# Block-wise context and maximum passes, and scaling, normalization and copies moved between engines, in a decoder kernel

## The diff under test

Context passes: the loops over groups of four blocks are written out as pipelines over single blocks; each engine interleaves block n with later steps of blocks n-1 to n-3. Maxima of the first product: ScalarE scales the fused tensor block by block, VectorE rounds each block between the maxima of earlier ones, and the maxima go to separate columns that one reduction joins. Merge: the factor of the second quantization is folded into the scale and bias of the ReLU, so VectorE only rounds; GpSimd adds the output bias to the residual ahead of time and writes the result back to X; ScalarE normalizes, as scale times value plus an offset that VectorE computes. Expert weights: loaded at the start of the block that takes the maximum of the fused tensor, and scaled and split by GpSimd during the maxima pass, into a buffer (`SH`) that the keys and values held before. Output: TensorE adds the residual through an identity product into the bank of the transposes, GpSimd instead of ScalarE copies the input, VectorE takes the statistics from the bank, ScalarE normalizes, and four blocks instead of two are in flight. Most removed lines are left out of the diff, since they stand in the kernel above.

```diff
+ROUNDS, EXPERTS = 4, 4
+WSCALE = 256.0
+def expert_weights(SH):
+    n = EXPERTS * FFN
+    flat = SH[:, :]
+    half = flat[:, 2 * n:4 * n].bitcast(F16)
+    full = [flat[:, 0:n], flat[:, n:2 * n]]
+    high = [half[:, 0:n], half[:, n:2 * n]]
+    low = [half[:, 2 * n:3 * n], half[:, 3 * n:4 * n]]
+    return full, high, low
...
+        KV = [SH[:, l * B * H // 2:(l + 1) * B * H // 2].rearrange("p (b d) -> p b d", b=B) for l in range(2)]
...
+                    def scaled(n):
+                        if n >= 4:
+                            dve.wait_ge(t_ps if transposed else m_ps, n - 3)
+                        dve.tensor_scalar(r32[0:src_rows, n % 4, 0:cols].rearrange("p (b d) -> p b d", b=NB),
+                                          src[0:src_rows, n * NB:(n + 1) * NB, :],
+                                          qi[0:src_rows, q:q + 1], MAGIC, ALU.mult, ALU.add).then_inc(r_ok, 1)
+                    def rounded(n):
+                        dve.wait_ge(r_ok, n + 1)
+                        dve.tensor_scalar(qb[0:src_rows, n % 4, 0:cols], r32[0:src_rows, n % 4, 0:cols], MAGIC, 127.0,
+                                          ALU.subtract, ALU.min).then_inc(q_ok, 1)
+                    for n in range(NBLK + 1):
+                        if n < NBLK:
+                            scaled(n)
+                        if n >= 1:
+                            rounded(n - 1)
...
+                    for n in range(NBLK + 2):
+                        if n < NBLK and transposed:
+                            columns(n)
+                        if n >= 2:
+                            product(n - 2)
...
+                    for n in range(NBLK + 2):
+                        if n < NBLK and transposed:
+                            columns(n)
+                        if n >= 2:
+                            result(n - 2)
...
+                    for l in range(2):
+                        last = dve.tensor_tensor(KV[l][0:CTX, n * NB:(n + 1) * NB, :], KB[0:CTX, n % 4, l, :, :],
+                                                 att_all[0:CTX, l, :].rearrange("p (a d) -> p a d", a=1)
+                                                 .to_broadcast([CTX, NB, H // 2]), ALU.add)
+                    last.then_inc(kv_ok, 1)
+                for n in range(NBLK + 3):
+                    if n < NBLK:
+                        scaled(n)
+                    if 1 <= n <= NBLK:
+                        rounded(n - 1)
+                    if n >= 3:
+                        values(n - 3)
...
+        fetched, parts = sem("fetched"), sem("parts")
+        full, high, low = expert_weights(SH)
         with nc.Block() as block:
+            @block.sync
+            def _(sp):
+                sp.dma_start(full[0].rearrange("p (e f) -> p e f", e=EXPERTS), dr["W1"].rearrange("e h f -> h e f"))\
+                    .then_inc(fetched, 16)
+                sp.dma_start(full[1].rearrange("p (e c h) -> p e c h", e=EXPERTS, c=OC),
+                             dr["W2"].rearrange("e (c p) h -> p e c h", p=P)).then_inc(fetched, 16)
             amax(block, 4, FUALL[:, :].rearrange("p (b s) -> p b s", b=B), w=(5,), more=(avg[:, :],))
...
         with nc.Block() as block:
+            @block.gpsimd
+            def _(pool):
+                pool.wait_ge(fetched, 32)
+                for w in full:
+                    pool.tensor_scalar(w, w, WSCALE, 1.0, ALU.mult, ALU.mult).then_inc(parts, 1)
+                pool.wait_ge(parts, 2)
+                for w, hi in zip(full, high):
+                    pool.tensor_copy(hi, w).then_inc(parts, 1)
+                pool.wait_ge(parts, 4)
+                for w, hi, lo in zip(full, high, low):
+                    pool.tensor_tensor(lo, w, hi, ALU.subtract).then_inc(parts, 1)
+                pool.wait_ge(parts, 6)
+            @block.scalar
+            def _(act):
+                act.wait_ge(quant, 2)
+                for n in range(NBLK):
+                    at = slice(n * TOK, (n + 1) * TOK)
+                    act.activation(FUALL[:, at], FUALL[:, at], ACT.Identity, bias=magic[:, :], scale=qi[:, 4:5])\
+                        .then_inc(f_scaled, 1)
...
             @block.vector
             def _(dve):
...
+                dve.memset(magic[:, :], MAGIC).then_inc(quant, 1)
                 dve.tensor_scalar(qavg32[:, :], avg[:, :], qi[:, 4:5], MAGIC, ALU.mult, ALU.add).then_inc(quant, 1)
...
+                dve.wait_ge(quant, 2)
                 dve.tensor_scalar(qavg[:, :], qavg32[:, :], MAGIC, 127.0, ALU.subtract, ALU.min).then_inc(quant, 1)
...
+                rounded(0)
+                rounded(1)
+                for n in range(NBLK):
+                    for oc in range(OC):
+                        k = n * OC + oc
+                        dve.wait_ge(h_ps, k + 1)
+                        dve.reduce_max(hall[:, k:k + 1], bk[k % 8][:, :], AX_X).then_inc(h_red, 1)
+                    if n + 2 < NBLK:
+                        rounded(n + 2)
+                dve.wait_ge(h_red, NBLK * OC)
+                dve.tensor_reduce(HM[:, :], hall[:, :].rearrange("p (i n) -> p n i", n=2 * OC), AX_X, ALU.max)\
+                    .then_inc(quant, 1)
...
-                        hidden(pe, i * 2 + n // OC, n % OC, bk[n][:, :]).then_inc(h_ps.sem, 1)
+                pe.wait_ge(quant, 3)
+                for n in range(NBLK):
+                    pe.wait_ge(f_round, n + 1)
+                    for oc in range(OC):
+                        k = n * OC + oc
+                        if k >= 8:
+                            pe.wait_ge(h_red, k - 7)
+                        hidden(pe, n, oc, bk[k % 8][:, :]).then_inc(h_ps, 1)
...
             @block.gpsimd
             def _(pool):
                 with pool.Fori(0, NBLK // 2) as i:
                     for j in range(2):
+                        hold(pool, spare_pool, s_ok.sem, s_ok.at(i, j - 1))
+                        pool.tensor_tensor(XF[:, j, :, :], X[:, bass.ds((i * 2 + j) * NB, NB), :],
+                                           bf2_all[:, :].rearrange("p (a h) -> p a h", a=1).to_broadcast([P, NB, H]),
+                                           ALU.add).then_inc(xf_ok.sem, 1)
+                    for j in range(2):
                         pool.wait_ge(var_ok.sem, var_ok.at(i, j + 1))
                         pool.tensor_tensor(rstd[:, j, :], rstd[:, j, :], half[:, :], ALU.pow).then_inc(rstd_ok.sem, 1)
+                    for j in range(2):
+                        hold(pool, spare_pool, n_ok.sem, n_ok.at(i, j + 1))
+                        pool.tensor_copy(X[:, bass.ds((i * 2 + j) * NB, NB), :], R[:, j, :, :]).then_inc(xw_ok.sem, 1)
...
+                        act.activation(HR[:, j, oc, :], bk[oc][:, :], ACT.Relu, bias=hbias[:, oc:oc + 1],
+                                       scale=hscale[:, :]).then_inc(hr_ok.sem, 1)
...
                 with act.Fori(0, NBLK // 2) as i:
                     relus(i, 1)
                     for j in range(2):
+                        act.wait_ge(nb_ok.sem, nb_ok.at(i, j + 1))
+                        for t in range(NB):
+                            last = act.activation(R[:, j, t, :], R[:, j, t, :], ACT.Identity,
+                                                  bias=nb[:, j, t:t + 1], scale=rstd[:, j, t:t + 1])
+                        last.then_inc(n_ok.sem, 1)
+                    for j in range(2):
                         act.wait_ge(t_ps.sem, t_ps.at(i, j + 1))
                         act.activation(CUR[:, bass.ds((i * 2 + j) * TOK, TOK)], bk[6 + j][:, :], ACT.Copy)\
                             .then_inc(t_ok.sem, 1)
...
             @block.vector
             def _(dve):
+                dve.tensor_tensor(hscale[:, :], sc[:, 5:6], qi[:, 5:6], ALU.mult).then_inc(folded, 1)
+                dve.tensor_scalar(hbias[:, :], bf1[:, :], qi[:, 5:6], None, ALU.mult).then_inc(folded, 1)
+                dve.sem_inc(s_ok.sem, s_ok.credit)
+                dve.sem_inc(xw_ok.sem, xw_ok.credit)
                 with dve.Fori(0, NBLK // 2) as i:
                     for j in range(2):
                         for oc in range(OC):
...
+                            dve.wait_ge(hr_ok.sem, hr_ok.at(i, j * OC + oc + 1))
+                            dve.tensor_scalar(QH[:, j, oc, :], HR[:, j, oc, :], MAGIC, MAGIC,
+                                              ALU.add, ALU.subtract).then_inc(q_ok.sem, 1)
...
+                        hold(dve, spare_dve, xf_ok.sem, xf_ok.at(i, n))
                         dve.wait_ge(y_ps.sem, y_ps.at(i, n))
...
+                        dve.scalar_tensor_tensor(R[:, j, :, :], bk[4 + j][:, :].rearrange("p (b h) -> p b h", b=NB),
+                                                 sc[:, 6:7], XF[:, j, :, :], ALU.mult, ALU.add).then_inc(s_ok.sem, 1)
+                        hold(dve, spare_dve, s_ok.sem, s_ok.at(i, n))
                         for t in range(NB):
                             last = dve.bn_stats(st[:, j, t, :], R[:, j, t, :])
...
                     for j in range(2):
```

(116 more changed lines are left out.)

232 lines of the change are left out of this document (84 added, 148 removed).

## The program it belongs to

```python
def bitnet_linear(x, W, b):
    w_scale = jnp.maximum(jnp.mean(jnp.abs(W)), 1e-05)
    qW = jnp.sign(W) * (jnp.abs(W) > 0.5 * w_scale).astype(W.dtype)
    i_scale = jnp.maximum(jnp.max(jnp.abs(x)), 1e-08) / 127.0
    qx = jnp.clip(jnp.round(x / i_scale), -128.0, 127.0)
    out = jnp.einsum('...i,oi->...o', qx, qW) * (w_scale * i_scale)
    return out + b
...
vis = bitnet_linear(dinov2_features, W_d2v, b_d2v)
image_embeds = bitnet_linear(vis, W_img, b_img)
fused = bitnet_linear(text_embeddings, W_txt, b_txt)
for Wa, ba in ((W_att0, b_att0), (W_att1, b_att1)):
    kv = bitnet_linear(image_embeds, Wa, ba)
    k = jnp.concatenate([kv, kv], axis=-1)
    scores = jnp.einsum('bse,bpe->bsp', fused, k) * inv_sqrt_e
    attn = jax.nn.softmax(scores, axis=-1)
    fused = fused + 0.1 * jnp.einsum('bsp,bpe->bse', attn, k)
avg_img = jnp.mean(image_embeds, axis=1, keepdims=True)
concatenated = jnp.concatenate([fused, jnp.broadcast_to(avg_img, (b, s, e))], axis=-1)
h = jax.nn.relu(bitnet_linear(concatenated, W_f1, b_f1))
return bitnet_linear(h, W_f2, b_f2)
...
x = _layernorm(x + _L0_attn_ref(...))
x = _layernorm(x + _L0_xattn_ref(x, ctx_768, ...))
x = _layernorm(x + _L0_ffn_ref(x, ...))
```

## Where the time went without the edit

| | us |
|---|---|
| median of the executions | 3006.16 (3005.99 to 3006.22) |
| the profiled execution | 3004.93 |
| its span in the profile | 3003.2 |

### Its profile

One profiled execution on the slowest core, in us unless ns is written; L12 is line 12 of the kernel. 1 busy time (PEld: TensorE's weight loads), 2 busy tenths in 40 slices (PEclk: granted clock), 3 DMA queues, 4 the chain that ended last, 5 costly groups with the idle time before them and its releaser, 6 DMA issues. The chain is left out here.

```text
span 3003.2 us, 64102 instructions
## 1 busy us (share of the span) xinstructions
PE 2567.5 (85%) x17911; PEld 1559.4 (52%) x17911; DVE 2310.5 (77%) x6780; ACT 2294.5 (76%) x4463; POOL 519.4 (17%) x380
## 2 busy tenths in 40 slices
PE   2999999999999624866649999999999999999993
PEld 1777777777777613642324444444444444444442
DVE  3678677777777565778968888888888888888888
ACT  2778877887888534323449999999999999999992
POOL 2122322232222200100111111111111111111112
PEclk7789878887888755988779999999999999999995
DMA  2000000000000010000021111111111111121112
GB/s 74 13 17 15 11 10 16 15 10 10 17 15 10 16 26 1 0 0 0 0 56 43 52 47 47 51 44 54 42 56 42 56 42 56 42 56 42 56 42 70
DMA packets 182535, 95.98 MB, mean 32 GB/s; under 512 B 22539, under 2 KB 179291, under 8 KB 182491
## 3 DMA queue, kind: packets, MB, share of 16 engines
q1 hardware_dynamic: 182491, 95.45, 11.4%
HBM read 78.10 MB, written 4.73 MB: 28 GB/s over the span
## 5 line engine op out<-in xcount | busy, mean ns | idle before, releaser
L1815 DVE TENSOR_TENSOR c_Hl<-c_HF,c_Hh 128x512 f16<-128x512 f32 x1028 | 679.5, 688 | 158.8 <-ACT c_Hh L1703 141.4
L1699 ACT ACTIVATE c_HF<-c_H,c_b 128x512 f32<-128x512 f32 x1028 | 710.7, 691 | 65.6 <-PE c_H L1638 45.0
L1703 ACT ACTIVATE c_Hh<-c_H,c_b 128x512 f16<-128x512 f32 x1028 | 706.1, 687 | 0.0
L1753 POOL TENSOR_TENSOR c_EX<-c_euler,c_D 128x16 f32<-128x16 f32 x65 | 188.6, 2902 | 1211.6 <-DVE c_D L1788 1211.6
L1636 PE MATMUL c_H<-c_Ch,c_W1h 128*128 128x512 f16 x1028 | 390.2, 380 | 0.0
L1637 PE MATMUL c_H<-c_Cl,c_W1h 128*128 128x512 f16 x1028 | 390.1, 379 | 0.0
L1638 PE MATMUL c_H<-c_Ch,c_W1l 128*128 128x512 f16 x1028 | 390.0, 379 | 0.0
L1647 PE MATMUL c_Y<-c_Hh,c_W2h 128*128 128x512 f16 x1024 | 388.1, 379 | 0.6 <-DVE c_Hl L1815 0.6
L1648 PE MATMUL c_Y<-c_Hh,c_W2l 128*128 128x512 f16 x1024 | 388.1, 379 | 0.0
L1649 PE MATMUL c_Y<-c_Hl,c_W2h 128*128 128x512 f16 x1024 | 388.1, 379 | 0.0
L554 ACT ACTIVATE a_E<-a_T,a_nm 128x128 f32<-128x128 f32 x1024 | 331.2, 417 | 33.2 <-DVE a_nm L642 31.3
(11 more groups left out here) (286 smaller groups left out, 4257.7 us busy)
## 6 DMA issues: line engine op xcount, KB each, us to landing
c_CWB<-c_rows SPq DMA_DIRECT2D x260, 256.0 KB, 4.1
a_QN<-a_QH SPq DMA_DIRECT2D x128, 32.0 KB, 1.8
a_KN<-a_KH SPq DMA_DIRECT2D x128, 32.0 KB, 1.8
out<-d_O SPq DMA_DIRECT2D x16, 256.0 KB, 2.3
a_QN<-a_QL SPq DMA_DIRECT2D x64, 32.0 KB, 1.8
a_KN<-a_KL SPq DMA_DIRECT2D x64, 32.0 KB, 1.8
CUR<-in_ctx SPq DMA_DIRECT2D x1, 1848.0 KB
c_rows<-c_CWR SPq DMA_DIRECT2D x65, 8.0 KB, 1.4
```

Of the source, the lines that this page charges most:

```text
L1699: act.activation(HF[:, k % 4, :], bH[k % 4][:, :], ACT.Gelu_apprx_tanh, bias=b1[:, g % EXPERTS, f:f + 1], scale=1.0 / WSCALE).then_inc(hf_ ...
L1703: act.activation(Hh[:, g % 2, f, :], bH[k % 4][:, :], ACT.Gelu_apprx_tanh, bias=b1[:, g % EXPERTS, f:f + 1], scale=1.0 / WSCALE).then_inc( ...
L1815: dve.tensor_tensor(Hl[:, g % 2, f, :], HF[:, k % 4, :], Hh[:, g % 2, f, :], ALU.subtract)\
```

## Forecast, written ahead of the run

The prediction took the changed stretches to be bounded by VectorE or chains between engines, the expert rounds untouched. Terms of -20, -7, -20, -10 and -9 sum to -66, +3 for GpSimd's disturbance: 3006 - 63 = 2943 us, range 2915 to 2966.

## Timing with the edit

The edit saved 2.6% of the run time.

| | us |
|---|---|
| median of the executions | 2925.92 (2925.22 to 2934.35) |
| before, measured again beside it | 3006.19 (2993 to 3011 over all runs of this study) |
| ratio to before | 0.9736, interval 0.9716 to 0.9756 |
| the profiled execution | 2934.35, span 2932.6 |

A forecast was written before the change was run, and what follows sets the result against it.

The forecast's parts named there:

- Context passes, forecast -20: Context passes: ScalarE, left waiting by VectorE's groups of four blocks, needs 28 us against about 40 for attention keys; -20 in all.
- Maxima, forecast -7: Maxima pass: two whole-tensor VectorE operations become blocks beneath a pipeline VectorE still bounds, 39.5 us maxima, some 6 us rounding; -7.
- GpSimd disturbing VectorE: Whole kernel: an allowance of +3 us for GpSimd disturbing VectorE.
- Expert weights, forecast -10: Start of expert stage: 9.6 us of VectorE preparation moves to GpSimd beneath the maxima, small loads remain; -10.
- Merge, forecast -20: Merge: VectorE loses scaling, residual addition and normalization; a ring of about 13 us per pair of blocks replaces 15.8; -20.
- Output, forecast -9: Output stage: ScalarE takes 17.9 us of normalization from VectorE, GpSimd carries powers and copies; about 41 us against 50; -9.
- TensorE's half clock: Output stage, slower side: four-byte products at half clock make the chain 20 us longer than VectorE was; slower overall 0.03.

## Afterwards

### Why the prediction was right in the whole and wrong in its parts

The prediction was 2943 us, with 2915 to 2966 as its range; 2926 us was measured, 80 us less than before where 63 were forecast. The main cause of the gain is that four stretches outside the attention and the expert rounds became shorter, by 75 us in the traces: the context passes 24.2, the output stage 20.2, the preparation of the expert weights 15.7 and the merge 15.0 us. The fifth changed stretch, the maxima, gave nothing. That the total came within 17 us of the forecast is in part luck: against their terms the maxima and the merge fell short by 7.4 and 5.0 us, and the context passes, the weights and the output gave 4.2, 5.7 and 11.2 us more.

- **Context passes, forecast -20, measured -24.2.** The step was that ScalarE idles because VectorE handles four blocks at a time. With the old order by four kept but the loops written out, the passes took 105.8 us, against 109.8 before and 85.6 after: interleaving block by block is worth 20.2 us, and the rest, 4.0, came with the loops written out. The forecast laid all of it to the interleaving. Its terms, 12 us in the pass for the attention keys and values and 5 to 6 in each of the other two, add up to 22 to 24 and not to 20; measured were 12.7, 5.8 and 5.7.
- **Maxima, forecast -7, measured +0.4. This step failed.** The forecast took about 6 us for all roundings, which is their undisturbed duration, and added 3 us in the whole kernel for GpSimd disturbing VectorE. The pass without GpSimd's work took 51.2 us: the block-wise form gives 9.6, more than forecast. GpSimd's work took all of it back: 7.0 us because four roundings on VectorE were stretched beside GpSimd instructions (one took 3.85 us for 0.43), and 3.0 because its cross-partition maximum starts 3.2 us late after other kinds of instruction. With instructions of four columns in place of 2048 the first part vanished and the second stayed (54.2 us).
- **Expert weights, forecast -10, measured -15.7.** The forecast removed VectorE's 9.6 us and left the time of the small loads as it was. That part failed: without 2 MB of weights ahead of them VectorE's first instruction came 4.7 us after the first load was issued, not 11.6. With the weights put back the stretch took 27.8 us again. Moving the weights under the maxima pass is thus worth 16 us at the expert stage and costs 10 in the maxima pass, 6 net.
- **Merge, forecast -20, measured -15.0.** The step was that the loop turns from VectorE's load into a ring through TensorE and ScalarE, at about 13 us for a pair of blocks. It did: ScalarE's pairs of copies of the transposed result come 13.4 us apart on average (15.7 before), and VectorE waits 26.0 us for the second products. Over the seven distances between eight pairs that is 16.1 us, and the start of the pass up to the first copy grew by 1.1. With the normalization back on VectorE the merge was 7.6 us shorter still (108.2), not longer, so VectorE's load isn't what holds it: moving the normalization cost 7.6 us, and the other edits of the merge gave 22.6 together. A gain of 23 us was expected of that run, and 15 of it didn't come. One reason in the trace is that GpSimd's copy then took 3.0 us for 0.6 beside VectorE's roundings, so that VectorE waited 11.6 us in all for the residual sum behind it; when that sum was moved elsewhere, VectorE's normalization stretched from 20.8 to 35.4 us and the merge took 116.1. How much of the 15 us each cause holds stays open.
- **Output, forecast -9, measured -20.2.** The stretch before was misread. It was put at 50 us, from about 2952 us on, where the trace has the stage's first instruction at 2940.6, and it was 62.6 us long. The time after was met (41 us forecast, 42.4 measured), but partly by luck: 41 doesn't follow from the terms given, of which the largest, GpSimd's powers and copies, add up to 30, and in the trace no engine was busy for more than 27.6 us of the stage. The gain needs four blocks in flight: with two, the stage took 73.2 us. The forecast named TensorE's half clock as a danger here, and the clock went the other way: it was granted at 0.50 (1.2 GHz) in this stage before, and at 1.00 (2.4 GHz) from 2900 to 2920 us with four blocks, 0.69 over the stage with two. What the clock alone is worth wasn't separated.

Why a rounding was stretched isn't seen directly. What the trace has is that each of the four stretched ones ends within 0.3 us of the end of a GpSimd instruction, while the maxima, which read PSUM, keep 0.62 us each. The Trainium skill, "SBUF — State Buffer", section "SBUF: two separate sides", says that VectorE in a two-port mode and GpSimd take a shared pair of ports exclusively for a whole instruction, so that the later one waits; by that rule, the trace agrees, and in both directions (the copy of 3.0 us in the merge).

The late start of the cross-partition maximum after ordinary GpSimd instructions is 3.2 us, with large and with tiny ones alike. It doesn't show where VectorE has a reduction of 8.7 us in front of it (at 1307.86 us it started 0.15 us after its input, though GpSimd had copied in the pass before). The Trainium skill, "GPSIMD Engine Reference", section "2.1 Instruction dispatch", gives about 6 us for the first call of freshly loaded code, with no visible instruction in the profile. The 3.2 us are about half of that, and whether they are such loading was not tried here.

### What to carry to other kernels

Before work is moved to an idle GpSimd, look at what VectorE does in that stretch: if it rounds or scales from SBUF to SBUF, as in these passes, price it at up to the length of the GpSimd instruction that it meets, not at its own. Where a chain passes through four engines, count the banks in flight before counting busy time: the same division of work took 42.4 us with four blocks and 73.2 with two. And find the first instruction of a stretch in the trace before pricing it; here a guess at its start put a stage of 62.6 us at 50, a larger error than that of any mechanism.

### What the runs showed of the hardware that was not expected

- A VectorE rounding of 128x512 took 0.43 us alone and up to 3.85 us beside a GpSimd instruction of 4.1 us; a GpSimd copy took 0.6 us alone and 3.0 beside eight roundings.
- GpSimd's cross-partition maximum started 0.15 us after its input when nothing else had run on GpSimd in the pass, and 3.2 us after it when six ordinary instructions had, of 2048 columns or of four.
- Small loads issued behind 2 MB of weights held the issuing queue: the issue of one (the gate weights) took 3.85 us before, 0.39 us when it stood first, and 4.16 us with the large weights put back ahead of it.
- TensorE's granted clock in the output stage was 0.50 throughout with two blocks in flight before, 1.00 from 2900 to 2920 us with four blocks, and 0.69 over the stage with two blocks and the new division of work.
